# Turning the cross-attention output on VectorE in 32x32 blocks instead of on TensorE

**Profiler page.** How to read it: one execution, slowest core, us unless ns; L and a number is a source line. 1 busy time by engine, 2 the same in 40 slices (tenths; PEclk the granted TensorE clock), 3 DMA queues, 4 the chain that set the end, 5 groups by cost and what they waited for, 6 DMA issues and landing times.

```text
span 179.1 us, 7215 instructions
## 1 busy us (share of the span) xinstructions
PE 159.0 (89%) x2682; PEld 117.8 (66%) x2682; DVE 141.6 (79%) x464; ACT 126.9 (71%) x283; POOL 87.9 (49%) x171
## 2 busy tenths in 40 slices
PE   6999497887888989999999999999799999998663
PEld 6978365564566766776788667877377668675343
DVE  2335979999976999999899899889878765868831
ACT  7266379673974768977866888847947879974670
POOL 4534667325103411356364275142744475698893
PEclk9999879999999999999999999999999999999999
DMA  5557113220332321320330133122310001010102
GB/s 133 175 207 224 40 48 96 73 60 18 93 76 49 80 66 37 91 63 9 81 91 18 38 76 78 35 62 51 77 37 29 7 6 31 2 33 0 33 0 59
DMA packets 19594, 11.11 MB, mean 62 GB/s; under 512 B 3188, under 2 KB 19188, under 8 KB 19560
## 3 DMA queue, kind: packets, MB, share of 16 engines
q1 hardware_dynamic: 19368, 10.26, 21.7%
q0 software_dynamic: 192, 0.39, 0.8%
HBM read 3.10 MB, written 1.05 MB: 23 GB/s over the span
## 4 chain that ended last, share of the span: by engine, by line
PE 62%; ACT 10%; issue 9%; DMA 6%; POOL 4%; DVE 4%; SPq 3%; ACTq 0%; POOLq 0%; DVEq 0%
PE self_bank L939 13%; PE pv_bank L939 12%; PE max_pair L939 8%; PE cross_bank L939 7%; PE soft_pair L939 7%; PE ffn_bank L939 7%; DMA bproj_all<-bproj_dram 4%; ACT probs L641 3%; PE self_bank L943 2%; SPq L363 2%; PE pv_bank L1115 2%; DMA qs<-qparts 1%; ACT hidT L711 1%; ACT vs L634 1%; DVE negmax L832 1%
## 5 line engine op out<-in xcount | busy, mean ns | idle before, releaser
L832 DVE TENSOR_REDUCE negmax<-max_pair 128x4 f32<-128x1024 f32 (+3 forms) x56 | 49.9, 915 | 6.8 <-PE max_pair L939 6.7
L641 ACT ACTIVATE probs<-soft_pair 128x1024 f32<-128x1024 f32 x40 | 41.1, 1027 | 9.8 <-PE soft_pair L939 9.3
L475 POOL TENSOR_TENSOR rstd<-vareps,exponent 128x2 f32<-128x2 f32 x24 | 17.2, 719 | 29.0 <-DVE vareps L747 28.7
L939 PE MATMUL pv_bank<-probs,vs 128*32 128x128 f32 (+3 forms) x512 | 19.0, 301 | 0.2 <-DVE x L864 0.2
L516 POOL TENSOR_TENSOR shared<-shared,tapped 128x256 f32<-128x256 f32 x24 | 17.6, 733 | 2.2 <-ACT tapped L675 1.5
L939 PEld LDWEIGHTS pv_bank<-probs,vs 128*32 128x32 f32 x512 | 13.4, 110 | 5.7 <-issue 1.8
L939 PE MATMUL max_pair<-ks,qs 64*64 64x128 bf16 (+3 forms) x512 | 15.9, 230 | 0.0
L939 PE MATMUL soft_pair<-qs,ks 64*64 64x128 bf16 (+3 forms) x512 | 15.8, 230 | 0.0
L939 PE MATMUL max_pair<-later_key,eye 64*64 64x128 bf16 (+1 forms) x224 | 11.2, 237 | 4.6 <-DMA qs<-qparts 1.4
L939 PEld LDWEIGHTS max_pair<-later_key,eye 64*64 64x64 bf16 x224 | 5.3, 105 | 11.4 <-issue 5.0
L524 POOL TENSOR_TENSOR hid<-hraw,cw 128x256 f32<-128x256 f32 x16 | 9.8, 613 | 5.4 <-DVE hraw L917 4.0
(11 more groups left out here) (182 smaller groups left out, 409.8 us busy)
## 6 DMA issues: line engine op xcount, KB each, us to landing
ks<-kparts SPq DMA_DIRECT2D x45, 64.0 KB, 2.0
qs<-qparts SPq DMA_DIRECT2D x45, 64.0 KB, 2.1
out_dram<-result SPq DMA_DIRECT2D x8, 128.0 KB, 1.9
ctxin<-ctxT_dram SPq DMA_DIRECT2D x1, 896.0 KB, 10.8
xin<-x_dram SPq DMA_DIRECT2D x1, 768.0 KB, 12.8
W<-weights_dram SPq DMA_DIRECT2D x1, 710.5 KB, 6.0
qs<-maxparts SPq DMA_DIRECT2D x32, 4.0 KB
xin<-x_dram SPq DMA_DIRECT2D x2, 128.0 KB, 2.5
```

What stands on the lines that cost most here:

```text
L475: nc.gpsimd.tensor_tensor(t["rstd"][b.par][:, :], t["vareps"][:, :], exponent[:, :], ALU.pow).then_inc(rstd_done[n], 1)
L641: nc.scalar.activation(probs[b.par][u][:, :, :], soft_pair[:, :].rearrange("p (r x) -> p r x", r=2), ACT.Exp).then_inc(exp_done, 1)
L832: nc.vector.tensor_reduce(negmax[:, :, first:first + n, t], of_unit(max_pair, 64 * t + 64, n, at), AX.X, ALU.max, negate=True).then_inc(ma ...
L939: return nc.tensor.matmul(out, lhsT, rhs, start=start, stop=stop, skip_group_check=True)
```

**Starting point.**

| | before |
|---|---|
| time, median of 3 runs | 180.59 us (178.65 to 180.62) |
| span of the profiled execution | 179.1 us |
| TensorE (PE) busy | 159.0 us, 89% |
| VectorE (DVE) busy | 141.6 us, 79% |
| ScalarE (ACT) busy | 126.9 us, 71% |
| GpSimd (POOL) busy | 87.9 us, 49% |
| chain of waits, by engine | PE 62%, ACT 10%, issue 9%, DMA 6% |

**Task.**

```python
x = x + _L0_attn_ref(_layernorm(x, axis=-1), ...)
x = x + _L0_xattn_ref(_layernorm(x, axis=-1), ctx_1024, Wq, Wk, Wv, Wo)
x = x + _L0_ffn_ref(_layernorm(x, axis=-1), ...)
...
# _L0_xattn_ref
scores = jnp.einsum('bhqd,bhkd->bhqk', q, k) * scale
scores = jnp.where(causal, scores, -jnp.inf)
attn = jax.nn.softmax(scores, axis=-1)
out = jnp.einsum('bhqk,bhkd->bhqd', attn, v)
out = out.transpose(0, 2, 1, 3).reshape(B, S, H * Dh)
return out @ Wo.T
```

**Patch.** The two ScalarE copies and the six TensorE transposes of each batch go away. VectorE turns the PSUM tile in place, each 32x32 block by itself, takes the reciprocal and multiplies as before, and turns the quotient, again in 32x32 blocks, straight into the SBUF tile that `o_proj` reads. The blocks leave the channels in another order, and the rows of the output weights are reordered on the host to match. In the lists of ScalarE and TensorE the removed steps are left out and nothing else moves. In VectorE's list each batch's two steps become four; the first three stand together (where something stood between the old two, it now stands behind the third or behind the fourth). `o2` has one buffer instead of two, and `outT` is gone. The first lines of the diff show VectorE's list for batch 0.

```diff
-        max_mid.1.0 div1.4.0 var1.5.0 stats1.6.0 reduce.2.0 div1.4.1 norm1.5.0 div1.4.2 rest_q.3.0 reduce.2.1 div2.0.0
-        div2.0.1 var1.6.0 reduce.2.2 rest_k.4.0 x2.0.0 reduce.2.3 stats3.0.0 x1.4.0 var3.0.0 reduce.2.4 norm3.0.0
+        max_mid.1.0 div1.4.0 var1.5.0 stats1.6.0 reduce.2.0 div1.4.1 norm1.5.0 div1.4.2 rest_q.3.0 reduce.2.1 div2.0.0 div2.0.1 div2.0.2
+        div2.0.3 var1.6.0 reduce.2.2 rest_k.4.0 x2.0.0 reduce.2.3 stats3.0.0 x1.4.0 var3.0.0 reduce.2.4 norm3.0.0
...
-        outT = two("outT", [P, 2, S])
         rden2 = sb("rden2", [P, H, 2])
-        o2, o2T = two("o2_", [P, T, C]), two("o2T", [C, S])
+        o2, o2T = sb("o2", [P, H, 2 * D]), two("o2T", [C, S])
...
-            def copy_outT(b, _):
-                act.wait_ge(pe_pv, b.count(2, 2))
-                if b.since(2):
-                    act.wait_ge(pe_out_t, b.count(1, -1))
-                nc.scalar.copy(outT[b.par][:, :, :].rearrange("p g q -> p (g q)"), bank_of("pv", b)[:, :]).then_inc(outT_done, 1)
-
-            def copy_o2T(b, _):
-                act.wait_ge(pe_o2_t, b.count(1, 1))
-                if b.since(2):
-                    act.wait_ge(pe_o, b.count(1, -1))
-                nc.scalar.copy(o2T[b.par][:, :], bank_of("pv", b)[:, 0:S]).then_inc(o2T_done, 1)
...
-            def divide_out2(b, product):
-
-                heads = bank_of("pv", b)[:, :].rearrange("p (n c) -> p n c", c=VW)
-                if not product:
-                    dve.wait_ge(pe_out_t, b.count(1, 1))
-                    if b.since(1):
-                        dve.wait_ge(o2_steps, b.count(2))
-                    nc.vector.reciprocal(rden2[:, :, :], heads[:, :, 16:32:8]).then_inc(o2_steps, 1)
+            def divide_out2(b, i):
+
+                blocks = bank_of("pv", b)[:, :].rearrange("p (n c) -> p n c", c=VW)
+                done = 4 * b.c + i
+                if i == 0:
+                    dve.wait_ge(pe_pv, b.count(2, 2))
+                    nc.vector.transpose(bank_of("pv", b)[:, :], bank_of("pv", b)[:, :]).then_inc(o2_steps, 1)
+                    return
+                dve.wait_ge(o2_steps, done)
+                if i == 1:
+                    nc.vector.reciprocal(rden2[:, :, :], blocks[:, :, 16:32:8]).then_inc(o2_steps, 1)
+                elif i == 2:
+                    nc.vector.tensor_tensor(o2[:, :, :].rearrange("p n (u d) -> p n u d", u=2),
+                                            blocks[:, :, 0:16].rearrange("p n (u d) -> p n u d", u=2),
+                                            rden2[:, :, :].unsqueeze(3).to_broadcast([P, H, 2, D]), ALU.mult).then_inc(o2_steps, 1)
                 else:
-                    dve.wait_ge(o2_steps, b.count(2, 1))
                     if b.since(2):
-                        dve.wait_ge(pe_o2_t, b.count(1, -1))
-                    nc.vector.tensor_tensor(o2[b.par][:, :, :].rearrange("p t (h u d) -> p (t h) u d", h=HALF, u=2),
-                                            heads[:, :, 0:16].rearrange("p n (u d) -> p n u d", u=2),
-                                            rden2[:, :, :].unsqueeze(3).to_broadcast([P, H, 2, D]), ALU.mult).then_inc(o2_steps, 1)
+                        dve.wait_ge(pe_o, b.count(1, -1))
+                    nc.vector.transpose(o2T[b.par][:, :].rearrange("p (n x) -> p n x", x=32),
+                                        o2[:, :, :].rearrange("p (r n) c -> p n r c", r=2)).then_inc(o2_steps, 1)
...
-            def out_t(b, _):
-                pe.wait_ge(outT_done, b.count(1, 1))
-                for t in range(T):
-                    for g in range(2):
-                        ins = nc.tensor.transpose(bank_of("pv", b)[:, (2 * t + g) * P:(2 * t + g + 1) * P], outT[b.par][:, g, t * P:(t + 1) * P],
-                                                  ident[:, :])
-                ins.then_inc(pe_out_t, 1)
-
-            def o2_t(b, _):
-                pe.wait_ge(o2_steps, b.count(2, 2))
-                two_transposes(bank_of("pv", b), o2[b.par]).then_inc(pe_o2_t, 1)
-
             def o_proj(b, _):
-                pe.wait_ge(o2T_done, b.count(1, 1))
+                pe.wait_ge(o2_steps, b.count(4, 4))
...
-        "v": by_pair(a["L0_xattn_Wv"], 1, 0, 2).T, "o": by_pair(np.ascontiguousarray(a["L0_xattn_Wo"].T), 0, 2, 1),
+        "v": by_pair(a["L0_xattn_Wv"], 1, 0, 2).T, "o": by_pair(np.ascontiguousarray(a["L0_xattn_Wo"].T), 2, 0, 1),
```

More of the change, by code:

```diff
@@ L66 @@
         hi_k.3.0 xnT.4.0 vs.3.0 act_q.4.0 mid_k.3.0 exp.0.0 act_kv.4.0 exp.0.1 exp.0.2 x2nT.3.0 max_hi.1.0 exp.0.3
[L67 to L80, removed]
+        exp.0.4 hi_q.3.0 exp.1.0 mid_q.3.0 hi_k.4.0 exp.1.1 o1T.4.0 exp.1.2 exp.1.3 xnT.5.0 max_hi.2.0
@@ new lines @@
+        act_q.5.0 exp.1.4 mid_k.4.0 x3T.0.0 vs.4.0 tap.0.0 x2nT.4.0 act_kv.5.0 hi_q.4.0 exp.2.0 tap.0.1
+        mid_q.4.0 tanh_r.0.0 exp.2.1 tanh_g.0.0 exp.2.2 hi_k.5.0 o1T.5.0 tap.0.2 max_hi.3.0 exp.2.3 tanh_g.0.1
+        exp.2.4 mid_k.5.0 skip.0.0 xnT.6.0 relu7.0.0 vs.5.0 exp.3.0 x2nT.5.0 act_q.6.0 exp.3.1 hi_q.5.0
+        hidT.0.0 skip.0.1 act_kv.6.0 mid_q.5.0 exp.3.2 exp.3.3 x3T.1.0 max_hi.4.0 hi_k.6.0 tap.1.0 o1T.6.0
+        tanh_r.1.0 mid_k.6.0 vs.6.0 exp.3.4 tap.1.1 tap.1.2 xnT.7.0 tanh_g.1.0 x2nT.6.0 act_q.7.0 hi_q.6.0
@@ new lines @@
+        exp.4.0 mid_q.6.0 act_kv.7.0 exp.4.1 skip.1.0 tanh_g.1.1 hi_k.7.0 skip.1.1 exp.4.2 max_hi.5.0 relu7.1.0
+        exp.4.3 o1T.7.0 vs.7.0 hidT.1.0 exp.4.4 mid_k.7.0 exp.5.0 x3T.2.0 exp.5.1 x2nT.7.0 tanh_r.2.0 hi_q.7.0
+        exp.5.2 tanh_g.2.0 mid_q.7.0 x3T.3.0 exp.5.3 tanh_r.3.0 skip.2.0 skip.2.1 max_hi.6.0 tap.2.0 tanh_g.2.1
+        tap.2.1 tap.2.2 tanh_g.3.0 tap.3.0 exp.5.4 tap.3.1 exp.6.0 hidT.2.0 relu7.2.0 exp.6.1 exp.6.2
+        tanh_g.3.1 x3T.4.0 exp.6.3 skip.3.0 tanh_r.4.0 skip.3.1 max_hi.7.0 relu7.3.0 tanh_g.4.0 exp.6.4 tap.3.2
@@ L81 @@
+        tap.4.0 tanh_g.4.1 exp.7.0 hidT.3.0 tap.4.1 exp.7.1 skip.4.0 relu7.4.0 tap.4.2 x3T.5.0 exp.7.2
+        tanh_r.5.0 skip.4.1 exp.7.3 tanh_g.5.0 tap.5.0 exp.7.4 tap.5.1 hidT.4.0 skip.5.0 skip.5.1 tap.5.2
+        relu7.5.0 x3T.6.0 tanh_g.5.1 tanh_r.6.0 tanh_g.6.0 hidT.5.0 tap.6.0 tap.6.1 tap.6.2 x3T.7.0 tanh_g.6.1
         tanh_r.7.0 skip.6.0 tap.7.0 tanh_g.7.0 skip.6.1 relu7.6.0 tap.7.1 hidT.6.0 tanh_g.7.1 skip.7.0 tap.7.2 relu7.7.0
@@ L94 @@
         max_mid.2.0 stats2.4.0 stats1.7.0 var2.4.0 reduce.3.0 norm2.4.0 phi_q.5.0 reduce.3.1 norm1.6.0 phi_k.5.0
-        reduce.3.2 rest_q.4.0 div2.1.0 kvsum.5.0 div2.1.1 route.0.0 reduce.3.3 div1.5.0 div1.5.1 route.0.1 div1.5.2
+        reduce.3.2 rest_q.4.0 div2.1.0 div2.1.1 div2.1.2 kvsum.5.0 div2.1.3 route.0.0 reduce.3.3 div1.5.0 div1.5.1 route.0.1 div1.5.2
         route.0.2 reduce.3.4 gate.0.0 x2.1.0 times_up.0.0 route.0.3 max_mid.3.0 x1.5.0 route.0.4 var1.7.0 route.0.5
         route.0.6 stats2.5.0 rest_k.5.0 route.0.7 stats3.1.0 var2.5.0 gate.0.1 reduce.4.0 times_up.0.1 norm2.5.0
-        reduce.4.1 var3.1.0 phi_q.6.0 reduce.4.2 div2.2.0 rest_q.5.0 norm3.1.0 div2.2.1 phi_k.6.0 reduce.4.3 finish.0.0
+        reduce.4.1 var3.1.0 phi_q.6.0 reduce.4.2 div2.2.0 div2.2.1 div2.2.2 rest_q.5.0 norm3.1.0 div2.2.3 phi_k.6.0 reduce.4.3 finish.0.0
@@ L99 @@
         norm1.7.0 kvsum.6.0 reduce.4.4 div1.6.0 div1.6.1 div1.6.2 max_mid.4.0 rest_k.6.0 x2.2.0 reduce.5.0 route.1.0
         x1.6.0 stats2.6.0 route.1.1 reduce.5.1 var2.6.0 route.1.2 stats3.2.0 route.1.3 norm2.6.0 var3.2.0 gate.1.0
-        route.1.4 times_up.1.0 reduce.5.2 rest_q.6.0 route.1.5 route.1.6 route.1.7 div2.3.0 phi_q.7.0 reduce.5.3
-        phi_k.7.0 div2.3.1 reduce.5.4 kvsum.7.0 gate.1.1 rest_k.7.0 times_up.1.1 div1.7.0 max_mid.5.0 div1.7.1 div1.7.2
+        route.1.4 times_up.1.0 reduce.5.2 rest_q.6.0 route.1.5 route.1.6 route.1.7 div2.3.0 div2.3.1 div2.3.2 phi_q.7.0 reduce.5.3
@@ L103 @@
+        phi_k.7.0 div2.3.3 reduce.5.4 kvsum.7.0 gate.1.1 rest_k.7.0 times_up.1.1 div1.7.0 max_mid.5.0 div1.7.1 div1.7.2
         reduce.6.0 norm3.2.0 x2.3.0 reduce.6.1 x1.7.0 stats2.7.0 stats3.3.0 var2.7.0 finish.1.0 var3.3.0 reduce.6.2
-        norm2.7.0 norm3.3.0 reduce.6.3 route.2.0 route.2.1 route.2.2 route.2.3 div2.4.0 route.2.4 rest_q.7.0 route.2.5
-        div2.4.1 route.2.6 gate.2.0 route.2.7 times_up.2.0 reduce.6.4 route.3.0 route.3.1 route.3.2 max_mid.6.0
+        norm2.7.0 norm3.3.0 reduce.6.3 route.2.0 route.2.1 route.2.2 route.2.3 div2.4.0 div2.4.1 div2.4.2 route.2.4 rest_q.7.0 route.2.5
@@ L106 @@
+        div2.4.3 route.2.6 gate.2.0 route.2.7 times_up.2.0 reduce.6.4 route.3.0 route.3.1 route.3.2 max_mid.6.0
         route.3.3 x2.4.0 gate.2.1 route.3.4 stats3.4.0 gate.3.0 reduce.7.0 times_up.2.1 times_up.3.0 var3.4.0 reduce.7.1
-        route.3.5 reduce.7.2 div2.5.0 route.3.6 norm3.4.0 finish.2.0 route.3.7 reduce.7.3 div2.5.1 reduce.7.4 route.4.0
+        route.3.5 reduce.7.2 div2.5.0 div2.5.1 div2.5.2 route.3.6 norm3.4.0 finish.2.0 route.3.7 reduce.7.3 div2.5.3 reduce.7.4 route.4.0
         max_mid.7.0 gate.3.1 x2.5.0 route.4.1 route.4.2 stats3.5.0 gate.4.0 times_up.3.1 times_up.4.0 route.4.3 var3.5.0
```

(31 more changed lines are left out.)

**Effect.** Change in run time: +5.0%.

The changed kernel takes 188.57 us (188.52 to 189.84) against 180.05 us (178.65 to 180.62) before, with one run more of the kernel before than in the table above: 8.5 us more, a ratio of 1.050 with a 95% interval of 1.044 to 1.056. It is slower. The profiled executions span 186.6 and 179.1 us.

What follows compares the result with a forecast made beforehand. TensorE was taken to bound the kernel's middle, with VectorE nearly as full and becoming the limit there. Gains of 0 + 1.5 + 1.0 = 2.5 us from 180.6 gave 178.1, stated as 178.3 us, 175.5 to 182.5 in eight of ten cases.

Steps and rivals of the forecast that it cites:

- the 0 for the first four batches: From 55 to 115 us: turns add 3.6 us to VectorE, 3.9 us free; TensorE's 2.6 us turn mostly into waits, gain 0.
- The price of the turns: Two added VectorE turns, 512 and 256 columns: 0.6 + 0.3 = 0.9 us per batch, from a 1,024-column pass of 1.22 us.
- 1.5 us for the last four batches: Gain counted there of TensorE's 2.6 us, as VectorE has room and ScalarE's copies were often waited for.
- the last four batches have room on VectorE: Last four batches: VectorE was taken to have room for the turns, one ground for the 1.5 us gain there.
- the hand-overs that fall away: Kernel's end: two hand-overs between engines vanish; four VectorE steps do the last batch's copy work about 1 us sooner.
- The strongest way to end slower: A 32x32 turn costs twice the estimate, 1.8 us per batch; VectorE falls 3.3 us behind by 115 us, time about 184 us.

**Why the prediction was wrong.**

The main cause of the slower time is the work that the change puts on VectorE: two turns of 0.72 and 0.43 us per batch, in a list that the middle of the kernel already waited for. With both turns left out and the rest of the change kept, the kernel took 181.2 us instead of 188.6 us. With the kernel before left whole and the same two turns added where nobody waits for them, it took 186.7 us instead of 180.2 us. Some 0.8 us of the loss arose over a fall of TensorE's clock: the engine waited 1.22 us for a VectorE step that stands behind a turn, and then its granted clock was 0.66 and 0.50 in the two stretches of 2 us from 76 us on.

- The forecast was 178.3 us with an upper bound of 182.5 us; 188.6 us were measured. The step that failed is the 0 for the first four batches: that VectorE has 3.9 us free between 55 and 115 us, that 3.6 us of turns fit there, and that loss and gain cancel. The idle 4 us weren't free. For the most part (2.8 us before) they are spots where VectorE waits for TensorE's scores, and those scores wait in turn for VectorE's reductions. VectorE was busy for 55.7 to 56.5 us of those 60 before, after, with no turn, with either turn and with the load alone: whatever was added, the list took longer. (With the turns moved behind the next reduction it was 53.3 us, and the kernel was slower still.) The distance between two reductions, which start at 55.04 and 139.72 us before, grew by 6.8 us with the change and by 4.6 us with the load alone, and the turns of the six batches between them are 6.9 us.
- The price of the turns was estimated at 0.6 + 0.3 = 0.9 us per batch from a reduction of 1,024 columns, without a fixed part. They took 1.15 us. That is 2.0 us over eight batches, and the smaller part of the miss of 10.3 us.
- The gain was overrated. TensorE's 5.3 us and ScalarE's copies were counted as 1.5 us for the last four batches. Without the turns, with all six transposes and both copies per batch gone, the kernel took 181.2 us against 180.2 us, ratio 1.005 (1.000 to 1.010): in the order kept, this relief gave no gain that can be measured. TensorE's weight loads then wait 7.9 us for the reductions instead of 4.2 us. The reason given, that ScalarE's copies were often waited for, doesn't stand in the trace before either: over the whole kernel the weight loads waited 0.3 us for the larger copies and 0.7 us for the smaller ones.
- That the last four batches have room on VectorE was wrong for two of them. The residual of batch 3 starts 5.40 us late and that of batch 6 7.39 us late: another 2 us were lost after 115 us, past the stretch for which the prediction had VectorE's busy time.
- At the end 1 us was expected from the hand-overs that fall away. From the end of the last value product to the last residual it took 5.3 us before (156.92 to 162.19 us) and 4.8 us after (164.31 to 169.14 us). The mechanism is there, with 0.4 us. It isn't more, since VectorE's list lets the turn start at 166.22 us only, 1.9 us after its data are there. These rows of VectorE after show that:

```profile
165.88 0.42 DVE L913 TENSOR_TENSOR result<-ffn_bank,base 128x256 f32<-128x256 f32 x1 [0.98 <-PE ffn_bank L927]
166.22 0.72 DVE L832 STREAM_TRANSPOSE pv_bank<-pv_bank 128x512 f32<-128x512 f32 x1
```

- The strongest way to end slower was named rightly in kind, VectorE falling behind, but its condition was that a turn costs 1.8 us per batch. It cost 1.15 us, and the time was above the 184 us of that case.

The Trainium skill, "Perfetto Trace Analysis", section "Identifying the Most-Contended Engine", takes the engine with the highest occupancy as the one to relieve first, and says that matmul busy time is not a good measure for TensorE, whose headroom it judges by the share of peak FLOPs and the busy share of the weight loads. The page of the profile before:

```profile
PE 159.0 (89%) x2682; PEld 117.8 (66%) x2682; DVE 141.6 (79%) x464; ACT 126.9 (71%) x283; POOL 87.9 (49%) x171
```

By matmul busy time TensorE comes first, with 89% against VectorE's 79%. By its weight loads, 66%, it comes behind VectorE. The runs agree with the second reading: relieving TensorE gave no gain that can be measured, and loading VectorE cost 6.5 us. The Trainium skill, "VectorE: DVE Perf Modes", section "Rules for kernel authors", calls VectorE's turn the fastest for 32x32 blocks. No run here turns such blocks on another engine. The larger turn took 0.72 us, which is longer than the four TensorE transposes that it replaces (0.44 us) and shorter than these and their ScalarE copy together (0.44 + 0.59 = 1.03 us). It costs this kernel time because it stands in VectorE's list, which the middle of the kernel waits for.

What stays open: the load alone gave 186.7 us and the whole change 188.6 us. Their intervals overlap, and no run tells whether the last 1.9 us are the place of the steps or nothing. The fall of the clock at 77 us, some 0.8 us, may be part of it, as the trace of the load alone has no such fall behind 28 us. Why the relief of TensorE and ScalarE brought nothing isn't settled: the lists were made for the kernel before, and steps that stood between the old two now stand behind them. Why the second turn alone was nearly free (0.7 us for 3.4 us of work), where both together cost 7.4 us for 9.2 us, was not taken apart either. An order made anew for all engines was not tried; two changes of VectorE's list by hand gained nothing.

**What to carry to other kernels.**

Two engines that hand work back and forth, here scores from TensorE and freed banks from VectorE, can both set the pace, here at 93% and 98% busy, and the idle rest of the less busy one can be part of the loop and not room for more work. Before work is moved, ask of the receiving engine which of its steps the giver waits for, and read what stands right behind the new steps in its list; an addition ahead of such steps is to be priced near its full length (here 9.2 us of load alone cost 6.5 us). What is taken off the giver may be worth nothing while it waits for the receiver, as here.

**What the runs showed of the hardware.**

- A 32x32-block turn of fp32 on VectorE took 0.71 to 0.72 us for 128x512, in place in PSUM as well as from SBUF to SBUF, and 0.43 to 0.45 us for 128x256 in SBUF. As an estimate from these two sizes, a column takes 1.0 to 1.1 ns and 0.15 to 0.18 us are fixed.
- TensorE's granted clock fell after a stretch with little TensorE work: 1.02 us busy of 2 us, with a wait of 1.22 us, and then 0.66 and 0.50 of full speed in the next two stretches of 2 us. The 0.50 is the level of 1.2 GHz. Two matmuls with 512 columns took 1.92 us there; in the kernel before they took 1.02 us at full clock. The lag against the kernel before grew by 0.8 us over that fall, from 2.42 to 3.18 us between two reductions. With one VectorE step moved, this fall was gone, another stood at 130 to 136 us, and the time didn't change. With the turns moved behind the next reduction TensorE had no work from 60 to 62 us, and the granted clock was 0.53, 0.50, 0.50 and 0.76 in the four stretches of 2 us from 62 us on. All the kernels here also have a fall between 20 and 28 us, the kernel before too.
- A normalisation (`xn`, two VectorE instructions between the same two reductions) took 1.10 us in the kernel after, 0.78 us without the turns and 0.59 us in the kernel before. In the kernel after GpSimd was at work all through it (0.75 us from 93.64 us, 0.72 us from 94.31 us), in the kernel before only at its very end (from 90.25 us). That GpSimd's work is what stretches it was not tested.
